# The head of a fused attention and expert kernel: order and queues of the first loads, distance of the norms, place of the staging copies

**Profile.** How to read it: one execution, slowest core, us unless ns; L and a number is a source line. 1 busy time by engine, 2 the same in 40 slices (tenths; PEclk the granted TensorE clock), 3 DMA queues, 4 the chain that set the end, 5 groups by cost and what they waited for, 6 DMA issues and landing times.

```text
span 527.1 us, 15377 instructions
## 1 busy us (share of the span) xinstructions
PE 430.1 (82%) x5094; PEld 341.6 (65%) x5095; DVE 323.5 (61%) x1153; ACT 241.4 (46%) x575; POOL 217.1 (41%) x313
## 2 busy tenths in 40 slices
PE   1858879999759899996867899999898877988990
PEld 1736667777547789984535567667566655688980
DVE  2554567888854555528764686585877756545553
ACT  1364663656630355501134567567656440155540
POOL 4042334545562444424366156246351344223441
PEclk9987999999975899999587999999999999599996
DMA  7899900000000121220000000000000000011215
GB/s 247 271 222 295 270 2 8 8 10 10 11 22 11 35 62 60 60 88 19 0 2 1 1 1 2 1 0 0 0 1 4 11 26 27 25 52 53 63 52 169
DMA packets 43298, 29.05 MB, mean 55 GB/s; under 512 B 7184, under 2 KB 39312, under 8 KB 43120
## 3 DMA queue, kind: packets, MB, share of 16 engines
q1 hardware_dynamic: 37488, 21.69, 14.7%
q0 software_dynamic: 2496, 5.13, 2.8%
q10 hardware_dynamic: 3264, 1.57, 1.0%
HBM read 13.23 MB, written 15.16 MB: 54 GB/s over the span
## 4 chain that ended last, share of the span: by engine, by line
PE 50%; DVE 20%; issue 9%; DMA 7%; ACT 6%; POOL 2%; DVEq 2%; SPq 1%; another core or an unknown queue 1%; POOLq 0%; ACTq 0%
PE S L1412 6%; PE bank L1422 5%; PE bank L1279 4%; ACT E L990 3%; PE S L1499 3%; PE S L1255 3%; PE S L1320 3%; PE bank L1452 3%; PE S L1500 3%; DVE nmax L529 3%; PE bank L1512 2%; DMA xg<-rows 2%; PE bank L1475 2%; PE bank L1228 2%; DVE stat L426 2%
## 5 line engine op out<-in xcount | busy, mean ns | idle before, releaser
L897 ACT ACTIVATE E<-S,nmax 128x256 f32<-128x256 f32 x128 | 58.9, 474 | 49.9 <-DVE nmax L529 45.9
L1130 POOL DMA_INDIRECT slots<-yo,token x46 | 44.0, 957 | 70.3 <-DVE yo L684 52.3
L1087 POOL TENSOR_TENSOR vs<-Va,rden 128x512 f32<-128x512 f32 x32 | 33.3, 1040 | 68.1 <-DVE rden L566 52.9
L990 ACT ACTIVATE E<-S 128x1536 f32<-128x1536 f32 x32 | 46.4, 1450 | 24.5 <-PE S L1503 24.5
L1412 PE MATMUL S<-xgT,W1s 128*128 128x128 f32 x368 | 51.3, 282 | 1.4 <-DVE xgT L670 1.3
L744 DVE TENSOR_REDUCE nm<-bank 128x2 f32<-128x512 f32 x64 | 41.1, 683 | 15.3 <-PE bank L1475 15.3
L1422 PE MATMUL bank<-W,hT 128*128 x368 | 48.8, 276 | 0.2
L529 DVE TENSOR_REDUCE nmax<-S 128x4 f32<-128x1024 f32 x32 | 39.0, 1218 | 15.8 <-PE S L1320 14.9
L952 ACT ACTIVATE hT<-S,b 128x128 f32<-128x128 f32 x92 | 28.8, 363 | 41.6 <-PE S L1412 38.7
L1412 PEld LDWEIGHTS S<-xgT,W1s 128*128 128x128 f32 x368 | 44.5, 191 | 4.7 <-issue 2.2
L1255 PE MATMUL S<-cst 128*128 128x256 f32 x132 | 47.1, 511 | 0.0
(11 more groups left out here) (179 smaller groups left out, 999.4 us busy)
## 6 DMA issues: line engine op xcount, KB each, us to landing
rows<-zeros SPq DMA_DIRECT2D x1, 8768.0 KB, 33.9
xg<-rows SPq DMA_DIRECT2D x46, 64.5 KB
W<-in_L_ffn_W SPq DMA_DIRECT2D x1, 2048.0 KB, 10.4
x<-in_L_attn_a_x SPq DMA_DIRECT2D x4, 256.0 KB, 3.7
yg<-in_select SPq DMA_DIRECT2D x1, 1024.0 KB, 9.5
yg<-slots SPq DMA_DIRECT2D x8, 128.0 KB, 3.5
yg<-slots ACTq DMA_DIRECT2D x8, 128.0 KB, 3.7
slots<-yo,token POOLq DMA_INDIRECT x46
```

What stands on the lines that cost most here:

```text
L897: last = act.activation(E[:, hp, h, c, :], S[hp % 2][:, h, c * T:(c + 1) * T], ACT.Exp, bias=nmax[:, hp, k:k + 1], accum_out=den[:, hp, k: ...
L990: act.activation(Eb[:, q % 2, :, :], S4[:, 0:3, :], ACT.Exp, scale=SCALE_B).then_inc(bs["exp"], 1)
L1087: pool.tensor_tensor(vs[:, q, :, :, :], v, r, ALU.mult).then_inc(a_vs, 1)
L1130: pool.indirect_dma_start(out=y_dram, out_offset=bass.IndirectOffsetOnAxis(token[:, turn_at, :], 0), in_=yo[:, turn_at % 2, :], in_offset=None
```

**Old kernel.**

| | us |
|---|---|
| median of 3 runs | 523.39 |
| lowest and highest | 522.45, 526.88 |
| profiled execution, own time | 528.96 |
| its span | 527.1 |

**Task.**

```python
def _layernorm(x, axis=-1, eps=1e-05):
    return (x - mean) / jnp.sqrt(var + eps)

def _L0_attn_a_ref(x, Mq, Mk, Mv):         # 8 heads, key size 64, value size 16
    q = (x @ Mq).reshape(B, H, C, K)
    k = (x @ Mk).reshape(B, H, C, K)
    v = (x @ Mv).reshape(B, H, C, V)
    scores = jnp.einsum('bhqk,bhck->bhqc', q, k).reshape(B * H, C, C)
    att = jax.nn.softmax(scores / jnp.sqrt(jnp.float32(K)), axis=1)
    att4 = att.reshape(B, C, H, C)
    out = jnp.einsum('bqhc,bhcd->bqhd', att4, v)
    return out.reshape(B, C, H * V)

x = x + _L0_attn_a_ref(_layernorm(x), Mq, Mk, Mv)
x = x + _L0_ffn_ref(_layernorm(x), w_gate, b_gate, W1, b1, W2, b2)   # each token to one of 8 experts
x = x + _L0_attn_b_ref(_layernorm(x), wq, w_down, wk_up, wv_up, wo)
x = x + _L0_ffn_ref(_layernorm(x), w_gate, b_gate, W1, b1, W2, b2)
```

**Modification.** The loads are issued on two queues: SyncE's has x in four parts with Mq behind the first and the constants other than the identity behind the second; ScalarE's has the identity, Mk and Mv. TensorE multiplies zeros by zeros 20 times before the first transposes. VectorE makes five statistics and four applications of the norm before the first evacuation, TensorE transposes batches 2 and 3 behind the first projections, and in the steps the norm of batch 4b+hp+4 is applied, while TensorE transposes batch 4b+hp+3, which was applied in the step before. GpSimd makes its staging copy in the first step of batches 0 to 2, where it was made in the fourth, and its large memsets follow five inverse deviations where they followed three. ScalarE's copies of masks and selectors begin three steps later. At the end of the attention the norm of batch 6 is applied behind the last reciprocal, and six keep-busy products between the router's parts are gone. Semaphores that only count were merged.

```diff
         @block.sync
         def _(sp):
-            for g in range(4):
+            def load_x(g):
+
                 sp.dma_start(x[:, 4 * g:4 * g + 4, :], x_view[:, 4 * g:4 * g + 4, :]).then_inc(x_loaded[g], 16)
-            sp.dma_start(cst[:, :], cst_in).then_inc(loaded, 16)
+
+            load_x(0)
             sp.dma_start(Mq[:, :], Mq_in).then_inc(loaded, 16)
-            sp.dma_start(Mk[:, :], Mk_in).then_inc(loaded, 16)
-            sp.dma_start(Mv[:, :], Mv_in).then_inc(loaded, 16)
+            load_x(1)
+            sp.dma_start(cst[:, P:NCST], cst_in[:, P:NCST]).then_inc(cst_loaded, 16)
+            load_x(2)
+            load_x(3)
             sp.dma_start(yg[:, :, 0:D], sel_in.rearrange("p (h k) -> p h k", h=HB)).then_inc(sel_loaded, 16)
             sp.dma_start(wq[:, :], wq_in).then_inc(b_loaded, 16)
             sp.dma_start(wdown[:, :], wdown_in).then_inc(b_loaded, 16)
...
                 if there(h - 2): route_places(n, h - 2, h % 2, pb[3])
-            def a_norm(c):
-
-                if there(c): norm_apply(0, c, c % 2)
-                if there(c + 1):
-                    dve.wait_ge(x_loaded[(c + 1) // 2], 16)
-                    norm_stats(0, c + 1, (c + 1) % 2)
+            def a_stats(c):
+
+                dve.wait_ge(x_loaded[c // 2], 16)
+                norm_stats(0, c, c % 2)
             dve.wait_ge(pool_const, 3)
-            a_norm(-1)
-            dve.wait_ge(x_loaded[0], 16)
-            norm_stats(0, 1, 1)
+            a_stats(0)
+            a_stats(1)
             norm_apply(0, 0, 0)
-            dve.wait_ge(x_loaded[1], 16)
-            norm_stats(0, 2, 0)
+            a_stats(2)
             norm_apply(0, 1, 1)
-
+            a_stats(3)
+            norm_apply(0, 2, 0)
+            a_stats(4)
+            norm_apply(0, 3, 1)
             def a_evacuate(b, p, i):
...
                 if hp >= 2 or lag:
                     a_outT(g - 2, (hp + 2) % 4)
-                if isinstance(b, int) and 4 * b + hp + 2 < B:
-                    if 4 * b + hp + 3 < B:
-                        dve.wait_ge(x_loaded[(4 * b + hp + 3) // 2], 16)
-                        norm_stats(0, 4 * b + hp + 3, (hp + 3) % 2)
-                    norm_apply(0, 4 * b + hp + 2, hp % 2)
+                if isinstance(b, int) and 4 * b + hp + 4 < B:
+                    if 4 * b + hp + 5 < B:
+                        a_stats(4 * b + hp + 5)
+                    norm_apply(0, 4 * b + hp + 4, hp % 2)
                 if hp == 0 and there(b - 3):
                     route_logits(0, b - 3, 1 - p, pb[3])
                 if hp == 1:
...
                     if there(b - 2) and nxt: norm_apply(1, b - 2, p)
                     if there(b - 1):
                         if not nxt:
-                            dve.sem_inc(norm[1]["go"], 1)
+                            dve.sem_inc(dve_goes, 1)
                         norm_stats(1, b - 1, 1 - p)
                 if not nxt:
                     if hp == 0: norm_apply(1, 5, 1)
                     if hp == 2: route_logits(0, 5, 1, pb[0])
                     if hp == 3:
                         route_places(0, 5, 1, pb[0])
-                        norm_apply(1, 6, 0)
             def a_recip(g, q):
                 dve.wait_ge(a_exp, g + 1)
...
             for hp in range(4):
                 a_step(7, hp, 1, True, False)
             a_recip(31, 3)
+            norm_apply(1, 6, 0)
             a_outT(30, 2)
             a_outT(31, 3)
             a_add(7, pb[0])
...
                     dst = xnT[:, 2 * c:2 * c + 2, :]
                 act.copy(dst, bank[:, 0:T].rearrange("p (t c) -> p t c", t=2)).then_inc(s["xnT"], 1)
+            act.dma_start(cst[:, 0:P], cst_in[:, 0:P]).then_inc(ident_loaded, 16)
+            act.dma_start(Mk[:, :], Mk_in).then_inc(loaded, 16)
+            act.dma_start(Mv[:, :], Mv_in).then_inc(loaded, 16)
             norm_out(0, 0, 0, pb[2])
             norm_out(0, 1, 1, pb[3])
...
                     norm_out(1, b - 2, p, pb[3])
                 if hp == 1 and not nxt:
                     norm_out(1, 5, 1, pb[1])
-                if isinstance(b, int) and 4 * b + hp + 2 < B:
-                    norm_out(0, 4 * b + hp + 2, hp % 2, pb[3])
-                if isinstance(b, int) and 4 * b + hp < len(copies):
-                    if 4 * b + hp == 0:
-                        act.wait_ge(loaded, 64)
+                if isinstance(b, int) and 4 <= 4 * b + hp + 3 < B:
+                    norm_out(0, 4 * b + hp + 3, (hp + 1) % 2, pb[3])
+                if isinstance(b, int) and 0 <= 4 * b + hp - 3 < len(copies):
+                    if 4 * b + hp == 3:
+                        act.wait_ge(ident_loaded, 16)
                         act.wait_ge(sel_loaded, 16)
-                    act.copy(*copies[4 * b + hp]).then_inc(copied, 1)
+                    act.copy(*copies[4 * b + hp - 3]).then_inc(copied, 1)
             for i in range(2):
                 a_evacuate(0, 0, i)
+            norm_out(0, 2, 0, pb[2])
+            norm_out(0, 3, 1, pb[3])
             for b in range(3):
                 for hp in range(4):
                     a_step(b, hp, b % 2, b > 0, True)
...
                 f = ffn[n]
                 pool.wait_ge(f["pos"], c + 1)
-                pool.sem_inc(f["go"], 1)
+                pool.sem_inc(pool_goes, 1)
                 for u in range(2):
                     place = pos[:, 2 * c + u:2 * c + u + 1] if own(2 * n + 1, c) else posb[:, p, u:u + 1]
                     pool.indirect_dma_start(out=rows, out_offset=bass.IndirectOffsetOnAxis(place, 0),
                                             in_=rows_of(2 * n + 1, c, p)[:, u, :], in_offset=None).then_inc(f[f"scat{p}"], 16)
-            for c in range(3):
+            for c in range(5):
                 inverse_deviation(0, c, c % 2)
             pool.memset(Vb[:, :, :, :, :], 0.0).then_inc(bs["const"], 1)
             pool.memset(ms[:, :, :], 0.0).then_inc(bs["const"], 1)
...
                 for hp in range(4):
                     if hp == 0:
                         pool.wait_ge(a_evd, b * 3 + 3)
-                    if hp == (3 if isinstance(b, int) and b < 3 else 0) and ahead:
+                    if hp == 0 and ahead:
                         pool.wait_ge(a_proj, b * 5 + 5)
                         if isinstance(b, int):
                             pool.wait_ge(norm[0]["xnT"], b + 3)
                         a_stage(b + 2, p)
-                    if isinstance(b, int) and 4 * b + hp + 3 < B:
-                        inverse_deviation(0, 4 * b + hp + 3, (hp + 3) % 2)
+                    if isinstance(b, int) and 4 * b + hp + 5 < B:
+                        inverse_deviation(0, 4 * b + hp + 5, (hp + 1) % 2)
                     a_values(b * 4 + hp, hp, p, lag)
                     if hp == 1 and there(b - 3):
                         scatter(0, b - 3, 1 - p)
...
                 s = norm[n]
                 pe.wait_ge(s["xn"], c + 1)
                 if n % 2 == 0 and not (n == 0 and c < 2):
-                    waits(pe, s["xnT"], c - (0 if n == 0 else 1))
+                    waits(pe, s["xnT"], c - (0 if n == 0 and c > 3 else 1))
                 for u in range(2):
                     last = pe.transpose(bank[:, u * P:(u + 1) * P], normed(n, c, p)[:, u, :], ident)
                 last.then_inc(s["xt"], 1)
...
                 for _ in range(n):
                     pe.matmul(S4[:, k, 0:2 * P], ident, cst[:, 0:2 * P], start=True, stop=True)
-            pe.wait_ge(loaded, 64)
+            pe.wait_ge(pool_const, 1)
+            for _ in range(20):
+                pe.matmul(S4[:, 0, 0:P], zeros[:, :], zeros[:, :], start=True, stop=True)
+            pe.wait_ge(ident_loaded, 16)
             norm_transpose(0, 0, 0, pb[2])
             norm_transpose(0, 1, 1, pb[3])
...
                     if hp == 1: norm_transpose(1, 5, 1, pb[1])
                     if hp == 2: logits(0, 5, 1, pb[0])
                     if hp == 3: ranks(0, 5, pb[0])
-                if isinstance(b, int) and 4 * b + hp + 2 < B:
-                    norm_transpose(0, 4 * b + hp + 2, hp % 2, pb[3])
+                if isinstance(b, int) and 4 <= 4 * b + hp + 3 < B:
+                    norm_transpose(0, 4 * b + hp + 3, (hp + 1) % 2, pb[3])
             pe.wait_ge(pool_const, 5)
+            pe.wait_ge(loaded, 48)
             for i in range(3):
                 a_project(0, 0, i, i > 0)
+            norm_transpose(0, 2, 0, pb[2])
+            norm_transpose(0, 3, 1, pb[3])
+            pe.wait_ge(cst_loaded, 16)
             for b in range(3):
                 for hp in range(4):
                     a_step(b, hp, b % 2, b > 0, True)
...
             a_final(7, pb[0])
             pe.wait_ge(a_x, 7)
             logits(0, 6, 0, pb[3])
-            keep_busy(2, 0)
             ranks(0, 6, pb[3])
-            keep_busy(1, 0)
             pe.wait_ge(norm[1]["xnT"], 7)
             norm_transpose(1, 7, 1, pb[1])
             pe.wait_ge(ffn[0]["pos"], 7)
             logits(0, 7, 1, pb[3])
```

(14 more changed lines are left out.)

**Effect.** The kernel now needs 3.0% less time.

The changed kernel takes 507.34 us (median of 6 runs, 505.63 to 510.09) where the kernel before takes 522.92 us beside it: ratio 0.970, 95% interval 0.9666 to 0.9734, so 15.6 us less. The profiled execution took 510.09 us with a span of 508.3 us.

A forecast was written before the change was run, and what follows sets the result against it. The prediction held the kernel bound by latency at first, then by an order of waits, not one full engine. Gains of 3, 9 and 1.5 us made 13.5; less 2 for the fill, 11.5, so 511.9 us, range 506 to 518.

The forecast's parts named there:

- the head: Start to first row maximum: projection weights and first batch come with under half the bytes ahead; 3 us off.
- 2 us charged for a wait: Batch 3, beginning near 62 us: GpSimd waits for the fill of zeros, ending near 65 us; 2 us taken off the gain.
- the end of the attention: Batch 6's norm (0.60 us) no longer precedes the last reciprocal, one keep-busy product (1.05 us) leaves the chain: 1.5 us.
- The mechanism named first: First six steps: reduction, norm and transposes stand in one chain before the next scores; afterwards norms stand two steps ahead.
- The term for batches 0 to 2: Three batches at 18.1 us each fall to 14.5 to 15.5 us, counted as 15: 9 us given back.
- the zeros: Head: multiplications with zeros, with two additional transposes before the first scores, take back part of the earlier loads' gain.
- Staging copies: Batches 0 to 2: TensorE waits 5.2 us for GpSimd's copies xb, which then come three steps sooner.
- The way to a slower kernel: Early norms delay VectorE's first evacuation, projections stall, the fill holds GpSimd, TensorE starts the first expert stage at low clock: 529 us.

**Why the prediction was right, and where a step was off.**

The change took the kernel from 522.92 to 507.34 us. The prediction was 511.9 us with a range of 506 to 518, so the direction and the range held, and the saving of 15.6 us was larger than the 11.5 us forecast. The traces, up to the last position of the router, give 20.5 us where the terms of the forecast make 11.5: the head 1.3 us more than forecast, batch 3 4.2 us that no term held, 2 us charged for a wait that cost nothing, the batches behind it 0.5 us and the end of the attention 1.0 us. The mechanism named first, norms made ahead of need, was right. The term for batches 0 to 2 came out by luck, and the largest term that was missing lay in batch 3.

**The main cause.** In the first six steps of the kernel before, a batch's norm and its transposes stood ahead of the next scores. Making the norms ahead of need took them out of that chain, and this is the largest part of the gain. With the norms moved alone in the kernel before, the time fell by 1.6% (ratio 0.984, interval 0.976 to 0.992), about 8.4 us; taken out of the changed kernel they cost it 1.2 points, 6.5 us. Batch 0 went from 20.8 to 14.6 us with the norms alone and to 12.0 with the whole change. The new loads with the products of zeros, alone, gave 0.7% (ratio 0.993, 0.990 to 0.996), 3.8 us. At the last row maximum these are 11.3 and 5.5 us of 18.0.

Not all of it is the length of the norms. While TensorE waited for them its granted clock fell, and the products behind the waits took longer. In the kernel before (first the chain, then 40 to 50 us with the clock as the third number from the end):

```profile
40.51 3.10 PE bank L1279 x32
```

```profile
40.00:50.00 10.00, 8.30 (x98) 6.55 (x96) 4.65 (x11) 3.75 (x13) 1.92 (x3) 0.68 0.98 294
```

In the changed kernel the clock in 40 to 50 us is 1.00 and 32 such products take 1.90 us. Over the five slow pieces of the chain between 33 and 51 us this adds up to 4.2 us of the 12.9 that batches 0 and 1 gave, an estimate from these rows; no run separates it.

**The head: forecast 3 us, measured 4.3.** The first maximum moved from 19.8 to 15.5 us. The prediction took the zeros for a cost that gives part of the gain back; they are a part of the gain. Without them the first 64 projection products took 5.89 us, the first 32 of these 3.47; with them 32 took 1.97, and the first maximum started at 15.5 in place of 17.2 us. The profile's granted clock reads 1.00 in both stretches, and yet 3.47 us is just what 32 equal products took in the kernel before at 76.8 us, where the clock reads 0.54. So here the durations tell and the column doesn't. The Trainium skill, "TensorE: Matmul & The Clock Gate", section "What's actually happening", has an idle array at 1.2 GHz and a busy one at 2.4; the durations agree in direction (108 against 62 ns for each of the first 32 products).

**Batches 0 to 2: forecast 9 us, measured 9.0, but by two errors that cancel.** They took 54.4 us before and 45.4 after. The forecast had 15 us for each. Batch 0 took 12.0 and batch 1 14.4: with four norms outside the steps, batch 0 is faster than the later, steady batches that served as the measure. Batch 2 took 19.0, 3.9 us longer than before. That the sum came out at 9.0 is luck.

**Why batch 2 grew: the fill, by another way than forecast.** The prediction let GpSimd wait for the fill of the rows with zeros at batch 3 and charged 2 us. That wait came (GpSimd stood 1.7 us for the fill, to 66.5 us) and cost nothing: what it held up was a staging copy that is used only in batch 4, and the chain of batch 3 doesn't pass through it. The fill does cost, but in batch 2 and on TensorE: it stands for 1.0 to 2.6 us at a time with no semaphore to wait for, 5.0 us in 38 to 61 us. With the fill held back until batch 2 was done, these gaps were gone, batch 2 took 12.7 us and batch 3 began at 53.7 in place of 60.9 us: 7.2 us are the transfers' price. Part of it is the clock again: behind the longest gap it reads 0.59 (59 to 61 us), and the scores there take 1.75 us where 1.06 is usual. In the kernel before, TensorE waited for norms and copies in that stretch, and no gap of this kind over 0.7 us shows in 38 to 66 us. The Trainium skill, "Runtime: NRT & Kernel Launch", section "Instruction fetch mechanics", says that the engine's sequencer fetches its program in 16 KiB blocks of 256 instructions over a DMA queue of its own while it runs, at a cost "mostly hidden". The trace agrees with the blocks (30 packets, 0.49 MB on the queue called instruction), and the gaps lie 127 products with 127 loads of weights apart. Beside 294 GB/s of fill the cost is not hidden: the gap in the middle of 32 equal products was 2.58 us, and the measurement decides. That the gaps are late blocks rests on three readings: each of the three ends 2.4 us behind a packet of the instruction queue; without the products of zeros, which the trace counts as 40, they come 37 to 40 products later in the program; and with the fill held back they are gone. Why a block comes late beside the fill, when its packet takes no longer, stays open.

**Staging copies: named as a part of the gain, by the trace worth nothing once the norms are early.** The prediction counted 5.2 us of waiting for them in batches 0 to 2. With the copies back in the fourth step of the changed kernel, TensorE waited 3.5 us for them again, and the last maximum started at 130.4 us against 130.7: as much of the other gaps had vanished. Its time, ratio 0.975 (0.968 to 0.982) where the changed kernel has 0.970, doesn't exclude a loss of some us. With the old norms they do count, 3.9 us at the last maximum together with the end of the attention. A wait that goes away is worth only what the next wait in the same stretch leaves.

**The step that was missing: batch 3.** The sum stopped at its first maximum and set its length equal. It went from 19.2 us (18.5 in a second trace) to 15.0. Before, its first projection began 2.6 us after that maximum, behind the staging copy, and then took 3.47 us where 1.90 us is the usual length, at a granted clock of 0.54, near the lower of its two levels (1.2 of 2.4 GHz):

```profile
75.96 0.73 POOL xb L1078
...
76.81 3.47 PE bank L1279 x32
```

The wait had stood in the rows that the prediction used, and was read into the wrong batch: of the 5.2 us of waiting for staging copies, 2.5 us lie before batch 3 and 2.7 us in it, behind 74.2 us. That the place of the copies is the cause is shown under the old norms: in two kernels that differ by it and the end of the attention, batch 3 took 18.5 us with the copies in the fourth step and 14.1 with them in the first. These 4.2 us are the largest term that the sum lacked; the head and the end of the attention, each about 1 us too small, are the others.

**The end of the attention: forecast 1.5 us, measured 2.5** from the last maximum to the last position. The part was not run alone. Whether the missing keep-busy products cost later stages anything is open: from the last position to the end the traces have 357.1 us before and 358.8 after, and between runs of the changed kernel alone the span varies from 503.7 us (granted clock 0.933) to 508.3 us (0.921). For the same reason the 20.5 us that two traces differ by at the last position and the 15.6 us of the medians don't agree exactly; which of the two is nearer for the attention alone, the runs don't settle.

**The way to a slower kernel** that was named did not occur. VectorE's early norms did hold its first evacuation until 10.49 us, and TensorE waited 0.8 us for it before its second projection, but in the kernel before even the first projection began only at 11.86 us.

**What to carry to other kernels.**

When a chain holds work that doesn't depend on it (here a norm and its transposes between two scores), moving it ahead by one step can be worth its length at each step and the engine's clock besides; here it gave 11.3 us at the last maximum, where the loads and the products of zeros gave 5.5. When a wait is taken out of a stretch, look in the same stretch for what came in meanwhile: here the blocks of TensorE's own program came late beside a bulk transfer, and turned the freed time into gaps. When a bulk transfer runs beside long straight-line code of an engine, count what it costs there (7.2 us here), and carry the sum one batch beyond where the change acts.

**What the runs showed of the hardware that was not expected.**

- A transfer of zeros at 294 GB/s stopped TensorE, which waited for no data of it, for 1.36, 0.98 and 2.58 us in one stretch. Without the transfer batch 2 was 6.3 us shorter.
- The stops lay 127 products (with as many loads of weights) apart in the program, and each ended 2.4 us behind a packet of the queue called instruction. With the 20 products of zeros gone from the head they came 37 to 40 products later in the program.
- The granted clock in the rows read 1.00 in 8 to 12 us both with and without the earlier products of zeros, while the first 32 projection products took 108 ns each without and 62 ns with them. 108 ns is also what they took in the kernel before at 76.8 us, where the clock reads 0.54.
